# Two graph layers on eight cores: the stages ahead of the layers laid out anew (order of products, ring of x, selection of neighbours, place of the degree factors)

### What does this kernel compute?

```python
# x (64, 128, 512) f32; adj (128, 128); bias (128,); W_* (512, 512); two scalars
def layer0(x, weight, bias):                         # weight = adj
    xn = transpose(x, (2, 0, 1))                     # n, b, l = 512, 64, 128
    x_norm = xn / maximum(norm(xn, axis=-1), 1e-12)
    sim = einsum('nbl,mbl->nm', x_norm, x_norm) / 64
    # each row keeps its 153 largest entries other than its own
    A = where(mask_of_top_153_not_self, sim, 0)
    deg = A.sum(axis=0)
    dinv = where(deg > 0, rsqrt(deg), 0)
    An = dinv[:, None] * A * dinv[None, :]
    return einsum('sd,sbl->dbl', An, einsum('nbl,lo->nbo', xn, weight)) + bias

def layer1(h, mask, W_lang, W_grav, W_V, W_O, gate, log_sigma):   # mask = adj
    z_l, z_g, v = h @ W_lang.T, h @ W_grav.T, h @ W_V.T
    A_l = maximum(cosine(z_l, z_l), 0) * not_eye
    A_g = exp(-distance2(z_g, z_g) / (2 * exp(log_sigma)**2)) * not_eye
    K = w * row_norm(A_l * mask) + (1 - w) * row_norm(A_g * mask)  # w = sigmoid(gate)
    return (K @ v) @ W_O.T

x = layernorm(x + layer0(x, adj, bias))
x = layernorm(x + layer1(x, adj, ...))
```

### What does the change do?

The program is laid out anew up to the layers. Buffers have fixed addresses that later stages use again. The three block sections before are one block now, so that no engine waits for another at their borders but by semaphores. W_lang is loaded first and its product made before the first gram; x lies in a ring of 32 rows, in 8 chunks, and squares are in pieces of four rows, added by VectorE (or row by row by GpSimd for the last half of the two largest). The self entries get -1e30 by four small products into the banks. The last two pairs are added tile by tile, so that tiles of the similarity can be copied and turned while others are still added. The selection starts from a constant threshold, makes four counts with moves on the engine that counts, and one round of eight maxima; a fifth count on ScalarE says how many of the eight to take, and flags (44 columns) say whether the slow branch is needed. The degree factors go onto the graph rather than onto x by adj. The last tile of W_V by W_O and the scaling and splitting of the second group's products leave the layers.

```diff
-CHUNKS = [2, 2, 4, 4, 4, 8, 8, 8, 8, 8, 8]
+CHUNKS = [2, 2, 4, 8, 8, 8, 16, 16]
+RING_ROWS = 32
-X_SLOTS, PAIR_SLOTS = 4, 4
+LOAD_ROWS, PIECE = 8, 4
+SQ_SLOTS, PAIR_SLOTS = 5, 4
+TAIL_PAIRS = 2
+TENSOR_BEFORE = {0: "warm20 ml0 ml1 reduce0 ml2 expand0 ml3 reduce1 reduce2 expand1", 1: "expand2", 2: "reduce3",
+                 3: "expand3", 5: "reduce4", 7: "expand4", 8: "reduce5", 9: "expand5", 11: "reduce6", 13: "expand6",
+                 21: "reduce7", 22: "expand7"}
+SCALAR_BEFORE = {0: "wl0 wl1 wl2 wl3 square0 square1 root0 widen0 square2",
+                 1: "mlhi0 mlhi1 mlhi2 root1 mlhi3 widen1 root2 square3.0 square3.1 widen2",
+                 3: "square4.0 square4.1", 4: "root3 square5.0 widen3 square5.1", 6: "square6.0",
+                 8: "root4 square6.1 widen4 square6.2", 9: "square6.3 root5", 10: "widen5", 13: "root6 square7.0",
+                 14: "square7.1 widen6", 18: "square7.2 square7.3", 19: "exps",
+                 22: "vh0 vh1 vh2 vh3 oh0 oh1 oh2 oh3", 24: "root7 widen7", 27: "gh0 gh1 gh2 gh3"}
+VECTOR_BEFORE = {0: "wlow0 wlow1 wlow2 wlow3 invert0 scale0 two2",
+                 1: "mllo0 invert1 mllo1 mllo2 mllo3 scale1 invert2 add3.1 scale2", 2: "two3 scale3 one3",
+                 3: "add4.1 invert3 two4", 4: "scale4 scale5", 5: "one4", 6: "scale6 scale7",
+                 7: "add5.1 two5 invert4 one5", 8: "add6.1 scale8 scale9", 9: "scale10 invert5",
+                 10: "scale11 scale12", 12: "two6 one6", 13: "scale13 scale14 invert6 scale15", 14: "add7.1",
...
-FAST_ROUNDS = 2
-AIM = TOPK - 4 * FAST_ROUNDS
+AIM = TOPK - 4
-DAMPED = (0.9, 0.8, 0.6)
+SPREAD = 1 / sqrt(B * L)
+FIRST_THRESHOLD = Z * SPREAD
+DAMPED = (1.0, 0.65, 0.5, 0.3)
+BY_ACT, BY_DVE = (0, 1), (2, 3)
...
+        for t in range(NT):
+            sp.dma_start(c["raw_l"][:, t, :], w_lang.rearrange("(t p) d -> p t d", p=P)[:, t, :]).then_inc(l_in[t], 16)
+        for n, (k, a, b) in enumerate(LOADS):
+            last = FIRST_ROW[k] + b
+            if last > RING_ROWS:
+
+                sp.wait_ge(scaled, (last - RING_ROWS) // 2)
+            elif last > RING_ROWS // 2:
+
+                sp.wait_ge(ml_done, NT)
+            load(n)
...
+        def ml(k):
+
+            pe.wait_ge(l_low, k + 1)
+            for t in range(NT):
+                target = banks[t][:, 0:width("ml", t)]
+                for n, (left, right) in enumerate((("l_hi", "l_hi"), ("l_hi", "l_lo"), ("l_lo", "l_hi"))):
+                    last = nc.tensor.matmul(target, c[left][:, k, tile_cols(t)], c[right][:, k, 0:width("ml", t)],
+                                            start=(k == 0 and n == 0), stop=(k == NT - 1 and n == 2))
+                if k == NT - 1:
+                    last.then_inc(ml_done, 1)
...
+        pe.wait_ge(lo_ready, PAIRS_ALL)
+        for t in range(NT):
+            for u in range(PAIRS_ALL - TAIL_PAIRS, PAIRS_ALL):
+                for j in range(2):
+                    last = gram_tile(u, j, t)
+            last.then_inc(tile_done, 1)
+            if t == NT - 2:
+                for to in (0, 1):
+                    for k in (0, 1):
+                        last = turn(pe, nc, c, banks, shared, k, to)
+                    last.then_inc(shared["turned"], 1)
...
-PRODUCTS = ([("vo", 0), ("vo", 1)] + [("ml", t) for t in reversed(range(NT))] + [("mg", t) for t in reversed(range(NT))]
-            + [("xw", b) for b in range(GROUP)] + [("xw_next", b) for b in range(GROUP)] + [("vo", 2)])
+GRAPH_TENSOR = ("product0 product1 product2 product3 product4 product5 product6 product7 product8 product9 product10 "
+                "flags product11 product12 degrees0 product13 degrees1 degrees2 degrees3 product14 product15 "
+                "mix0 mix1 spread mix2 mix3")
+GRAPH_SCALAR = ("rows0 rows1 rows2 rows3 count0.0 count0.1 count1.0 count1.1 full0 count2.0 count2.1 full1 count3.0 "
+                "count3.1 last2 last3 last0 last1 full2 full3 own0 own1 own2 own3 full4 full5 full6 full7 own4 own5 "
+                "root own6 own7 graph0 graph1 graph2 graph3 column")
+GRAPH_VECTOR = ("high0 high1 part0 part1 high2 high3 late0 late1 late2 late3 count0 count1 count2 count3 "
+                "left2 left3 top2 top3 left0 left1 top0 top1 raise replace2 flags replace3 replace0 replace1 own0 own1 "
+                "branch keep0 keep1 keep2 keep3 own2 own3 own4 roots own5 graph0 diag graph1 graph2 graph3 own6 own7")
...
+        def graph_part(t):
+            dve.wait_ge(graph_high, t + 1)
+            nc.vector.scalar_tensor_tensor(out=c["graph_lo"][:, t, :], in0=graph[:, t, :], scalar=deg[:, 3, t:t + 1],
+                                           in1=c["graph_hi"][:, t, :].bitcast(F32), op0=ALU.mult, op1=ALU.subtract
+                                           ).then_inc(shared["graph_split"], 1)
...
+        def count_above(n, t):
+            if n == 0:
+                dve.wait_ge(sim_ready, t + 1)
+            else:
+                dve.wait_ge(moved["dve"], n)
+            nc.vector.tensor_scalar(c["over"][:, t, :], sim[:, t, :], thr[:, n, t:t + 1], None, ALU.is_gt, ALU.add,
+                                    accum_out=count[:, n, t:t + 1]).then_inc(counted["dve"], 1)
...
+        def take_above(t):
+
+            dve.wait_ge(*((moved["dve"], COUNTS) if t in BY_DVE else
+                          (moved["act"], (COUNTS - 1) * len(BY_ACT) + BY_ACT.index(t) + 1)))
+            nc.vector.scalar_tensor_tensor(out=left[:, t, :], in0=sim[:, t, :], scalar=thr[:, COUNTS, t:t + 1],
+                                           in1=sim[:, t, :], op0=ALU.is_le, op1=ALU.mult).then_inc(left_ready, 1)
...
-            scale_xw(0)
-            for k in range(1, NT):
-                scale_xw(k)
-                split_xw(k - 1)
...
-TENSOR_ORDER = ([("vo", 0, 3), ("mix", 1, 0), ("mix", 1, 1), ("h_t", 0, 0), ("h_t", 0, 1), ("mix", 1, 2),
+TENSOR_ORDER = ([("mix", 1, 0), ("mix", 1, 1), ("h_t", 0, 0), ("h_t", 0, 1), ("mix", 1, 2),
```

More of the change, by code:

```diff
@@ L100, in steps_before @@
 def steps_before(order, pair):
[L102 to L121, removed]
+    steps = []
@@ new lines, in steps_before, with turn, width @@
+    for step in order.get(pair, "").split():
+        name = step.rstrip("0123456789.")
+        steps.append((name, [int(n) for n in step[len(name):].split(".") if n]))
+    return steps
+def turn(pe, nc, c, banks, shared, k, to):
+    pe.wait_ge(shared["w_ready"], 2 * (k + 1))
+    pe.wait_ge(shared["w_copied"], to + 1)
+    return nc.tensor.transpose(banks[to][:, tile_cols(k)], c["w_rows"][:, k, tile_cols(to)], c["ident"][:])
+def width(kind, t):
+    return (t + 1) * P if kind in ("ml", "mg") else N
@@ new lines, with buffers, at, put @@
+ROW = N * 4
+FOUR = NT * ROW
+def buffers(nc):
+    base = 16512
+    x_ring, sq = base + 6912, base + 6912 + RING_ROWS * ROW
+    xn = sq + SQ_SLOTS * FOUR
+    xn_hi, xn_lo = xn + 2 * FOUR, xn + 4 * FOUR
+    wide = xn + 6 * FOUR
+    own = wide + 2 * FOUR // 4 + 1024
+    ml, x_sb, raw_v, raw_o, last = own, own + 2 * FOUR, own + 3 * FOUR, own + 4 * FOUR, own + 5 * FOUR
+    small = {"at": base}
+    made = {}
+    def at(name, place, shape, dt=F32):
+        made[name] = nc.alloc_sbuf_tensor_at(name, shape, dt, offset=place)
+    def put(name, shape, dt=F32):
+        size = (2 if dt == BF16 else 4)
+        for d in shape[1:]:
+            size *= d
+        at(name, small["at"], shape, dt)
+        small["at"] += (size + 31) // 32 * 32
+        assert small["at"] <= x_ring, name
+    for name in ("ident", "ones", "twos", "adj", "mask"):
+        put(name, [P, P])
+    put("ident_b", [P, P], BF16)
+    put("self_b", [P, P], BF16)
+    put("zeros_b", [P, N], BF16)
+    for rows in sorted(set(CHUNKS)):
+        put(f"rows{rows}", [P, rows])
+    for name in ("bias", "gate", "log_sigma", "eps", "table_idle", "root_idle", "exp_idle"):
+        put(name, [P, 1])
+    put("scal", [P, 8])
+    put("rank2", [P, 8])
+    put("top8", [P, NT, 8])
+    put("within", [P, NT, 8])
+    put("flags", [P, 44])
+    put("thr", [P, COUNTS + 1, NT])
+    put("ahead", [P, COUNTS, NT])
+    put("count", [P, COUNTS + 1, NT])
+    put("shift", [P, COUNTS])
+    put("any_bad", [P, 1], I32)
+    put("deg", [P, 4, NT])
+    put("stats", [P, 2, GROUP, 6])
+    put("moments", [P, 2, GROUP, 2])
+    put("sd", [P, 2, GROUP, 3])
+    for g in range(GROUPS):
+        for m in "lg":
+            put(f"sq_{m}{g}", [P, GROUP])
+            put(f"row_{m}{g}", [P, 4, GROUP])
+        put(f"norm{g}", [P, 3, GROUP])
+    at("x_ring", x_ring, [P, RING_ROWS, N])
+    at("sq", sq, [P, SQ_SLOTS, PIECE, N])
+    at("xn", xn, [P, PAIR_SLOTS, 2, N])
+    at("xn_hi", xn_hi, [P, PAIR_SLOTS, 2, N], F32R)
+    at("xn_lo", xn_lo, [P, PAIR_SLOTS, 2, N], F32R)
+    at("inv_wide", wide, [P, 2, NT, P])
+    at("root", wide + 4096, [P, 2, NT, max(CHUNKS)])
+    at("inv", wide + 4608, [P, 2, NT, max(CHUNKS)])
+    at("ml_hi", ml, [P, NT, N], F32R)
+    at("ml_lo", ml + FOUR, [P, NT, N], F32R)
+    at("x_sb", x_sb, [P, GROUP, N])
+    at("raw_v", raw_v, [P, NT, N])
```

(153 more changed lines are left out.)

1220 lines of the change are left out of this document (548 added, 672 removed), and 8 rows, old and new, of the table VECTOR_BEFORE.

### What does the profiler show before the change?

How to read it: one execution, slowest core, us unless ns; L and a number is a source line. 1 busy time by engine, 2 the same in 40 slices (tenths; PEclk the granted TensorE clock), 3 DMA queues, 4 the chain that set the end, 5 groups by cost and what they waited for, 6 DMA issues and landing times.

```text
span 322.7 us, 4102 instructions; the slowest of 8 cores (319.6 to 322.7 us)
## 1 busy us (share of the span) xinstructions
PE 295.8 (92%) x1512; PEld 252.0 (78%) x1512; DVE 234.4 (73%) x408; ACT 154.3 (48%) x250; POOL 72.2 (22%) x65
## 2 busy tenths in 40 slices
PE   7896969999999999999995968889999999999992
PEld 6885858999999999988564868657788898797871
DVE  1486986898789794830499995993879728477984
ACT  4156654663556222320657553462446623554874
POOL 2000130541306040000556430735100011030330
PEclk9596676888888888888887698999999999999997
DMA  8593599899500000000400000000400000000033
GB/s 220 170 274 118 181 290 317 291 288 367 229 2 0 0 2 0 0 2 0 130 2 2 1 0 2 2 0 0 117 16 0 2 0 0 2 0 1 3 130 130
DMA packets 7174, 26.56 MB, mean 82 GB/s; under 512 B 1008, under 2 KB 1136, under 8 KB 6000
## 3 DMA queue, kind: packets, MB, share of 16 engines
q1 hardware_dynamic: 7152, 26.28, 25.5%
HBM read 24.18 MB, written 2.10 MB: 81 GB/s over the span
## 4 chain that ended last, share of the span: by engine, by line
PE 32%; DVE 15%; issue 3%; ACT 1%; DVEq 0%; ACTq 0%
PE bank L1054 7%; PE bank L1056 7%; PE bank L1055 7%; DVE left L797 2%; PE bank L525 1%; DVE w_rows L803 1%; DVE work L698 1%; PE bank L557 1%; PE bank L558 1%; PE bank L559 1%; PE bank L1081 1%; DVE left L744 1%; PE bank L1062 1%; DVE top L786 1%; DVE above L739 1%
## 5 line engine op out<-in xcount | busy, mean ns | idle before, releaser
L366 PE MATMUL bank<-xn_lo,xn_hi 128*128 128x512 f32 x256 | 108.6, 450 | 3.8 <-DVE xn_lo L324 3.8
L369 PE MATMUL bank<-xn_hi 128*128 128x256 f32 x256 | 78.5, 307 | 0.0
L366 PEld LDWEIGHTS bank<-xn_lo,xn_hi 128*128 128x128 f32 x256 | 57.2, 224 | 12.7 <-DVE xn_lo L324 4.5
L278 ACT ACTIVATE xn_hi<-xn 128x1024 fp32r<-128x1024 f32 x32 | 33.7, 1057 | 54.7 <-DVE xn L317 30.2
L369 PEld LDWEIGHTS bank<-xn_hi 128*128 128x128 f32 x256 | 57.8, 226 | 0.0
L317 DVE TENSOR_TENSOR xn<-x_ring,bank 128x1024 f32<-128x1024 f32 x32 | 37.6, 1214 | 11.4 <-PE bank L354 11.4
L238 POOL TENSOR_TENSOR sq<-sq 128x1024 f32<-128x1024 f32 (+1 forms) x12 | 25.1, 2088 | 89.9 <-DVE sq L238 89.4
L324 DVE TENSOR_TENSOR xn_lo<-xn,xn_hi 128x1024 fp32r<-128x1024 f32 x32 | 39.8, 1259 | 7.3 <-ACT xn_hi L278 7.3
L263 ACT ACTIVATE sq<-x_ring 128x2048 f32<-128x2048 f32 (+1 forms) x17 | 30.4, 1802 | 8.8 <-DMA x_ring<-in_x 8.7
L238 DVE TENSOR_TENSOR sq<-sq 128x2048 f32<-128x2048 f32 (+2 forms) x14 | 20.7, 1486 | 6.6 <-ACT sq L263 6.6
L374 PE MATMUL bank<-xn_hi 128*128 128x256 f32 x64 | 19.7, 308 | 0.0
(11 more groups left out here) (273 smaller groups left out, 644.8 us busy)
## 6 DMA issues: line engine op xcount, KB each, us to landing
x_ring<-in_x SPq DMA_DIRECT2D x6, 2048.0 KB, 13.5
x_ring<-in_x SPq DMA_DIRECT2D x3, 1024.0 KB, 8.8
x_sb<-in_x_own SPq DMA_DIRECT2D x8, 256.0 KB, 8.2
out<-raw_o SPq DMA_DIRECT2D x8, 256.0 KB, 2.0
x_ring<-in_x SPq DMA_DIRECT2D x2, 512.0 KB, 4.7
raw_l<-in_L_gnn_W_lang SPq DMA_DIRECT2D x1, 1024.0 KB, 15.0
raw_g<-in_L_gnn_W_grav SPq DMA_DIRECT2D x1, 1024.0 KB, 15.5
raw_v<-in_L_gnn_W_V SPq DMA_DIRECT2D x1, 1024.0 KB, 17.3
```

Of the source, the lines that this page charges most:

```text
L278: nc.scalar.activation(xn_hi[:, s, :, :], xn[:, s, :, :], ACT.Copy).then_inc(hi_ready, 1)
L366: nc.tensor.matmul(banks[t][:], left, xn_lo[:, s, j, :], start=start, stop=False, skip_group_check=True)
L369: last = nc.tensor.matmul(hh(banks, t).rearrange("p (m n) -> p m n", n=P), left, blocks[:, a:b + 1:b - a, :], start=start and t in (0, 2), ...
```

### How fast was the old version?

| what | value |
|---|---|
| time, median of 3 runs | 323.96 us (322.76 to 324.58) |
| span of the profiled execution, slowest core | 322.7 us (cores: 319.6 to 322.7) |
| TensorE busy | 295.8 us (92%) |
| VectorE busy | 234.4 us (73%) |
| ScalarE busy | 154.3 us (48%) |
| GpSimd busy | 72.2 us (22%) |
| HBM read | 24.18 MB |
| granted TensorE clock, mean of this core | 0.864 |

### Faster or slower?

Change in run time: -5.7%.

The changed kernel takes 305.91 us (median of 4 runs; lowest 305.68), against 324.04 us for the kernel before beside it: the ratio is 0.9428 (95% interval 0.9409 to 0.9446), so 5.7% faster, 18.1 us by the medians. The forecast was 291 us, 281 to 305: the side was right, the size was too large by 15 us.

The account below looks back on a forecast made before the run. Three stages in series: TensorE bounds the similarity, VectorE's chain the selection, and the layers run at clock 1.0. 324 less 11, 20 and 3.4 is 289.6; 291 us predicted with late handoffs, range 281 to 305.

Parts of the forecast that it names:

- 39 to 41 us for this stage: Last gram to first product over the graph: VectorE's chain decides, 39 to 41 us in place of 60, gaining 20.
- the first stage, forecast to end 11 us sooner: Building the similarity matrix: TensorE sets the pace, 3.76 us a pair from about 21 us, ending at 143 for 154.
- 3.4 us from the layers: Layers, at clock 1.0: only the last V-times-O tile leaves the chain, saving 3.43 us.
- products beside the selection are free: Middle stage: products for the graph stage still fit under VectorE's work, so moving them costs nothing.
- The slow branch: Selection: one of 512 rows misses the window of eight; 20 rounds take 108 us, 399 in all; slower given 0.04.
- late handoffs: Between ScalarE and VectorE: some of 16 handoffs will be late, so 291 us is said rather than 289.6.

### Why was the prediction right about the side and wrong about the size?

**The main cause of the measured gain** is the stage between the last gram (the last product that builds the similarity) and the first product of x over the graph: 60.0 us before and 39.5 us after (medians over the cores), while the stages on either side kept their lengths within 0.3 us (152.2 and 152.2 us; 110.1 and 109.9 us). VectorE's busy time in that stage fell from 51.45 to 28.88 us: no statistics, no written self entries, no second round of maxima and replacements, no separate pass to mark what lies above the threshold, no scaling of x by adj, and the mask made in the first stage. The forecast gave 39 to 41 us for this stage, and that term held.

**Inside that term some items were wrong and evened out, which is luck in part.** On the slowest core the similarity was whole after 4.0 us (forecast 4), counts, cuts and maxima took 13.1 us (16.5), flags and replacements 5.4 (4), two subtractions and the branch 3.9 (5), keeping the graph 4.5 (3.2), and the way from there to the first product 10.1 (6): 40.9 us in all, with 38.7 forecast. Part of the gain was not VectorE's work at all: with GpSimd's eight splits of weights left out of the kernel before, and VectorE's operations as they were, the stage took 55.6 us and the kernel 1.3% less time, and the changed kernel has none of those splits in this stage. Conversely work on VectorE does not count one for one: eight more maxima (5.1 us) lengthened the new stage by 2.7 us, and statistics and self entries (5.7 us) left out of the kernel before shortened the old one by 3.0 us. The 4.4 and 3.0 us cannot be simply added, as both hold the self entries. The other 13 us or more of the 20.5, for the second round, the marking and masking that became one pass, and the rest, were read from the traces and not tried one by one.

**The step that failed: the first stage, forecast to end 11 us sooner.** The forecast let TensorE start on the pairs of batch rows at about 21 us and go on without a pause at 3.76 us a pair, the old pace at clock 0.81, which ends at 141 us; it took 143 us, since VectorE had little slack. So it gave 2 us to all waits for scaled pairs. The last gram started at 152.2 us. On the slowest core the steady pace would have made 10.4 pairs by 60 us, and 8.0 were made (7.1 before); the other 24 took 93 us, 3.9 us a pair. TensorE was no longer the limit there: at a granted clock of 0.93, better than the 0.81 assumed, it was busy 82.8 of those 93 us, and idle 6.1 us between 60 and 80 us and 4.1 us between 100 and 120 us. In the first gap it waited for the sums of squares that the factors of a chunk of 16 rows need; in the second for pairs behind the same sums, behind ScalarE's rounding of W_V and W_O (4.2 us, ahead of the high parts of two scaled pairs), and VectorE's low parts lasted 2.2 us each beside GpSimd's splits of them.

With GpSimd's additions of squares left out (norms from half of the squares of the two largest chunks) the last gram started at 143.4 us, and the ratio to the kernel before was 0.9228 and not 0.9428. So these sums and the waits for them cost about 9 us of the stage. That this is the forecast end of 143 us is luck: it came with 8.0 pairs by 60 us and 3.5 us a pair after, on a kernel that leaves work out. Giving the additions to VectorE instead changed nothing that can be told (0.9445, 0.9415 to 0.9474): GpSimd takes 1728 ns a row, and VectorE's xn_lo (the low part of a scaled pair) lasts 1454 ns beside it (1350 with the additions on VectorE), while VectorE pays 2286 ns for four rows itself and was then busy 19.2 to 19.8 of the 20 us from 60 us on. Smaller chunks, which would need fewer rows summed before a pair can be scaled, and another place for the roundings of W_V and W_O were not tried, so how much of the loss is the amount of work and how much its order stays open.

VectorE's operations on two SBUF tiles lasted longer beside GpSimd: a block of 128 columns read from two SBUF tiles took 1044 ns while GpSimd subtracted, and 278 ns with GpSimd's splits left out. Additions of 512 columns with one input in PSUM took 680 ns beside the same GpSimd operations and 682 ns without them. The Trainium skill, SBUF — State Buffer, section "SBUF: two separate sides", says that VectorE and GpSimd share one port pair as an exclusive lock for a whole instruction, which holds against VectorE's two-port modes and, where GpSimd's operation reads SBUF, against its operations with two SBUF inputs. The traces agree with it in these two cases.

**The second step that failed: 3.4 us from the layers.** The last tile of the product of V by O did leave the chain, but the layers took 109.9 us on the slowest core and 109.5 before. The first group's mix over the graph now holds the product that spreads the degree factors (0.86 us), which stood ahead of the layers before, and began at a lower granted clock (its first products started 0.43 us apart, the later ones 0.23). So it took 13.4 us; before, 14.3 us went to mix and tile together. Then TensorE waited 1.3 us for the first normalised rows, which the tile had covered. Cores at the same clock show what the change alone gave. Before, four cores were granted 1.00 in the mix and took 109.5 to 109.8 us for the layers, four had 0.90 to 0.92 and took 110.5 to 110.9. After, the three at 1.00 took 108.4 us and the five at 0.91 took 109.8 to 110.0. So this term is worth about 1 us and not 3.4, and the slowest core lost even that as its mix was granted 1.00 before and 0.91 after. An operation on the chain that also hides a wait is not worth its own length when it goes.

**The forecast's claim that products beside the selection are free** was half right. With 72 of their 96 matmuls left out the stage was 0.9 us shorter and the kernel no faster (305.94 us), but TensorE's granted clock in the rest of the stage was 0.59 in place of 0.91 (on one core each), so how much its order alone costs stays open.

The slow branch, the feared way to a slower kernel, would have added 108 us and was not taken. The two missed terms, 11 and 3.4 us, added back to 291 (which holds 1.4 us for late handoffs) give 305.4, next to the measured 305.9.

### What carries over to other kernels?

When a stage is rebuilt so that the bound engine starts sooner, do not price it as the first start plus pairs times the old pace. Sum the engines that feed it, ScalarE, VectorE and GpSimd, stretch by stretch, at durations taken while they run together: an average over the stage hid two stretches of 20 us that held all of TensorE's 10 us of idle time. In a serial selection chain, count operations first (VectorE's busy time fell from 51 to 29 us as the stage went from 60 to 40 us here, though single changes came through only by half), and then look for small operations that last 1.0 to 1.3 us with GpSimd at work. Before taking an operation off the chain, ask which wait it covers.

### What did the runs show of the hardware that was not expected?

Tiny VectorE operations can last as long as a GpSimd instruction beside them: steps on two columns took 0.16 us and 1.06 to 1.29 us in the same chain. Taking one of them away can move the delay onto the next: with the statistics and self entries left out, the multiplication of the steps went from 335 to 666 ns on average.

From 52 to 140 us of the kernel before the granted clock was 0.81 to 0.84 on every core. In the changed one, whose grams multiply the same data by the same number of columns, it was 0.92 to 0.98 on average from 60 to 148 us, by core, and 1.00 in many stretches. It did not fall when the first gap closed: with GpSimd's additions left out TensorE was busy 19.5 of 20 us at 1.00 on one core. The Trainium skill, TensorE: Matmul & The Clock Gate, Part 1, tells of a peak-current limiter at 13/16 of the clock, 0.81, once three cores of a die run dense matmuls. The grams of the kernel before agree. The layers do not: from 240 to 280 us TensorE was busy for all 40 us on all eight cores of both kernels and was granted 1.00, here on the slowest core of the changed one, and the measurement decides:

```profile
240.00:280.00 40.00, 40.00 (x225) 33.84 (x225) 24.20 (x52) 17.68 (x33) 4.92 (x4) 1.00 0.00 1
```

What decides between the two was not tried.
